# In the last units of an audio tower, a rounding constant moves from two VectorE operations to one of ScalarE and one of VectorE

## The diff under test

For units 56 to 62 the constant that rounding adds and subtracts is no longer made by `round_bits` and `round_magic`. ScalarE takes the absolute value of the scaled tile, times 2^22 (`round_size`, straight after `output` of the unit before), and VectorE limits it to between 1.5 and 6 times 2^22 (`round_limits`, in the place of `round_magic`). The constant is then no power of two times 1.5, but a number of the same size. Unit 63 keeps the old form.

```diff
+SIZED = 56
...
+            def round_size(row, q):
+                n = row.v * UNITS + q
+                act.wait_ge(scaled_done, n + 1)
+                wait(act, integer_done, n)
+                f(magic[:, :, :], scaled[:, :, :], ACT.Abs, scale=TWO_22).then_inc(size_done, 1)
...
-                on(centre, 56, 0, 1, 2, 3); on(copy_quant, 55); on(output, 55, 0, 1, 2, 3)
+                on(centre, 56, 0, 1, 2, 3); on(copy_quant, 55); on(output, 55, 0, 1, 2, 3); on(round_size, 56)
                 on(decay_squared, 60, (0, 0)); on(sigmoid, 61, 0); on(sigmoid, 62, 1, 0, 2); on(sigmoid, 63, 3)
                 on(decay_squared, 60, (0, 1)); on(centre, 57, 0, 1, 2, 3); on(copy_quant, 56)
-                on(output, 56, 0, 1, 2, 3); on(multiplier, 60, 0); on(sigmoid, 63, 1, 0, 2); on(sigmoid, 62, 3)
+                on(output, 56, 0, 1, 2, 3); on(round_size, 57); on(multiplier, 60, 0); on(sigmoid, 63, 1, 0, 2); on(sigmoid, 62, 3)
                 on(decay_ratio, 60, (0, 0)); on(centre, 58, 0, 1, 2, 3); on(copy_quant, 57)
-                on(output, 57, 0, 1, 2, 3); on(decay_squared, 60, (1, 0)); on(decay_ratio, 60, (0, 1))
+                on(output, 57, 0, 1, 2, 3); on(round_size, 58); on(decay_squared, 60, (1, 0)); on(decay_ratio, 60, (0, 1))
...
-                on(centre, 62, 0, 1, 2, 3); on(copy_quant, 61); on(output, 61, 0, 1, 2, 3)
+                on(centre, 62, 0, 1, 2, 3); on(copy_quant, 61); on(output, 61, 0, 1, 2, 3); on(round_size, 62)
...
+            def round_limits(row, q):
+                dve.wait_ge(size_done, row.v * UNITS + q - SIZED + 1)
+                v.tensor_scalar(magic[:, :, :], magic[:, :, :], 1.5 * TWO_22, 6.0 * TWO_22, ALU.max,
+                                ALU.min).then_inc(magic_done, 1)
...
-                on(stats2, 57, 1, 2); on(round_bits, 56); on(stats2, 57, 3); on(round_magic, 56)
+                on(stats2, 57, 1, 2); on(stats2, 57, 3); on(round_limits, 56)
...
-                on(stats2, 63, 0, 1, 2); on(round_bits, 62); on(stats2, 63, 3); on(round_magic, 62)
+                on(stats2, 63, 0, 1, 2); on(stats2, 63, 3); on(round_limits, 62)
```

More of the change, by code:

```diff
@@ L274, in program @@
         bits_done = sem("bits_done")
+        size_done = sem("size_done")
         magic_done = sem("magic_done")
@@ L837, in closing @@
                 on(decay_ratio, 56, (1, 1)); on(multiplier, 56, 1); on(sigmoid, 61, 2, 1, 3); on(sigmoid, 60, 2)
-                on(centre, 56, 0, 1, 2, 3); on(copy_quant, 55); on(output, 55, 0, 1, 2, 3)
+                on(centre, 56, 0, 1, 2, 3); on(copy_quant, 55); on(output, 55, 0, 1, 2, 3); on(round_size, 56)
                 on(decay_squared, 60, (0, 0)); on(sigmoid, 61, 0); on(sigmoid, 62, 1, 0, 2); on(sigmoid, 63, 3)
                 on(decay_squared, 60, (0, 1)); on(centre, 57, 0, 1, 2, 3); on(copy_quant, 56)
-                on(output, 56, 0, 1, 2, 3); on(multiplier, 60, 0); on(sigmoid, 63, 1, 0, 2); on(sigmoid, 62, 3)
+                on(output, 56, 0, 1, 2, 3); on(round_size, 57); on(multiplier, 60, 0); on(sigmoid, 63, 1, 0, 2); on(sigmoid, 62, 3)
                 on(decay_ratio, 60, (0, 0)); on(centre, 58, 0, 1, 2, 3); on(copy_quant, 57)
-                on(output, 57, 0, 1, 2, 3); on(decay_squared, 60, (1, 0)); on(decay_ratio, 60, (0, 1))
+                on(output, 57, 0, 1, 2, 3); on(round_size, 58); on(decay_squared, 60, (1, 0)); on(decay_ratio, 60, (0, 1))
                 on(decay_squared, 60, (1, 1)); on(centre, 59, 0, 1, 2, 3); on(copy_quant, 58)
-                on(decay_ratio, 60, (1, 0)); on(output, 58, 0, 1, 2, 3); on(decay_ratio, 60, (1, 1))
-                on(multiplier, 60, 1); on(centre, 60, 0, 1, 2, 3); on(copy_quant, 59); on(output, 59, 0, 1, 2, 3)
-                on(centre, 61, 0, 1, 2, 3); on(copy_quant, 60); on(output, 60, 0, 1, 2, 3)
-                on(centre, 62, 0, 1, 2, 3); on(copy_quant, 61); on(output, 61, 0, 1, 2, 3)
+                on(decay_ratio, 60, (1, 0)); on(output, 58, 0, 1, 2, 3); on(round_size, 59); on(decay_ratio, 60, (1, 1))
+                on(multiplier, 60, 1); on(centre, 60, 0, 1, 2, 3); on(copy_quant, 59); on(output, 59, 0, 1, 2, 3); on(round_size, 60)
+                on(centre, 61, 0, 1, 2, 3); on(copy_quant, 60); on(output, 60, 0, 1, 2, 3); on(round_size, 61)
+                on(centre, 62, 0, 1, 2, 3); on(copy_quant, 61); on(output, 61, 0, 1, 2, 3); on(round_size, 62)
                 on(centre, 63, 0, 1, 2, 3); on(copy_quant, 62); on(output, 62, 0, 1, 2, 3)
@@ L1255, in closing @@
                 on(block_pow, 57); on(block_factor, 57); on(recurrence, 59, 1); on(stats2, 58, 0, 1, 2)
-                on(round_bits, 57); on(stats2, 58, 3); on(round_magic, 57); on(stats2_joined, 58); on(round_add, 57)
+                on(stats2, 58, 3); on(round_limits, 57); on(stats2_joined, 58); on(round_add, 57)
                 on(recurrence_in, 60); on(round_subtract, 57); on(mean_and_var, 58); on(round_product, 57)
@@ L1259, in closing @@
                 on(recurrence, 60, 0); on(block_inverse, 58); on(recurrence_in, 61); on(block_pow, 58)
-                on(block_factor, 58); on(running_sum, 63, 1); on(stats2, 59, 0, 1, 2); on(round_bits, 58)
-                on(stats2, 59, 3); on(round_magic, 58); on(stats2_joined, 59); on(round_add, 58)
+                on(block_factor, 58); on(running_sum, 63, 1); on(stats2, 59, 0, 1, 2);
+                on(stats2, 59, 3); on(round_limits, 58); on(stats2_joined, 59); on(round_add, 58)
                 on(round_subtract, 58); on(mean_and_var, 59); on(round_product, 58); on(gated, 63)
@@ L1264, in closing @@
                 on(recurrence, 61, 0); on(block_pow, 59); on(block_factor, 59); on(recurrence, 61, 1)
-                on(stats2, 60, 0, 1, 2); on(round_bits, 59); on(stats2, 60, 3); on(round_magic, 59)
+                on(stats2, 60, 0, 1, 2); on(stats2, 60, 3); on(round_limits, 59)
                 on(stats2_joined, 60); on(round_add, 59); on(round_subtract, 59); on(mean_and_var, 60)
@@ L1268, in closing @@
                 on(block_max, 60); on(block_max_y, 60); on(block_inverse, 60); on(block_pow, 60)
-                on(block_factor, 60); on(recurrence, 62, 1); on(stats2, 61, 0, 1, 2); on(round_bits, 60)
-                on(stats2, 61, 3); on(round_magic, 60); on(stats2_joined, 61); on(round_add, 60)
+                on(block_factor, 60); on(recurrence, 62, 1); on(stats2, 61, 0, 1, 2);
+                on(stats2, 61, 3); on(round_limits, 60); on(stats2_joined, 61); on(round_add, 60)
                 on(round_subtract, 60); on(mean_and_var, 61); on(round_product, 60); on(block_max, 61)
                 on(block_max_y, 61); on(recurrence, 63, 0); on(block_inverse, 61); on(block_pow, 61)
-                on(block_factor, 61); on(recurrence, 63, 1); on(stats2, 62, 0, 1, 2); on(round_bits, 61)
-                on(stats2, 62, 3); on(round_magic, 61); on(stats2_joined, 62); on(round_add, 61)
+                on(block_factor, 61); on(recurrence, 63, 1); on(stats2, 62, 0, 1, 2);
+                on(stats2, 62, 3); on(round_limits, 61); on(stats2_joined, 62); on(round_add, 61)
                 on(round_subtract, 61); on(mean_and_var, 62); on(round_product, 61); on(block_max, 62)
                 on(block_max_y, 62); on(block_inverse, 62); on(block_pow, 62); on(block_factor, 62)
-                on(stats2, 63, 0, 1, 2); on(round_bits, 62); on(stats2, 63, 3); on(round_magic, 62)
+                on(stats2, 63, 0, 1, 2); on(stats2, 63, 3); on(round_limits, 62)
                 on(stats2_joined, 63); on(round_add, 62); on(round_subtract, 62); on(mean_and_var, 63)
```

## The computation

```python
def _fp4_round(a):
    e = jnp.clip(jnp.floor(jnp.log2(jnp.maximum(a, TINY))), 0.0, 2.0)
    step = jnp.exp2(e - 1.0)
    return jnp.round(a / step) * step
...
amax = jnp.max(jnp.abs(xb), axis=-1, keepdims=True)
e = jnp.floor(jnp.log2(jnp.maximum(amax, TINY)))
scale = jnp.where(amax > 0, jnp.exp2(e - 2.0), 1.0)
...
xs = xb / scale
q = jnp.sign(xs) * _fp4_round(jnp.clip(jnp.abs(xs), 0.0, FP4_MAX))
y = scale * (xs + jax.lax.stop_gradient(q - xs))
...
h = h + _L0_ffn_ref(_layernorm(h, axis=-1), ...)      # x_q @ w_q.T + bias
```

## Baseline

| | us |
|---|---|
| median of 3 runs | 1135.74 (1134.61 to 1138.9) |
| the profiled execution's own time | 1140.93 |
| its span | 1139.2 |
| busy in the span: PE | 1046.9 (92%) |
| busy: DVE (VectorE) | 1033.1 (91%) |
| busy: ACT (ScalarE) | 969.6 (85%) |
| busy: POOL (GpSimd) | 540.2 (47%) |

### Profiler output for the unedited kernel

How to read it: one execution, slowest core, us unless ns; L and a number is a source line. 1 busy time by engine, 2 the same in 40 slices (tenths; PEclk the granted TensorE clock), 3 DMA queues, 4 the chain that set the end, 5 groups by cost and what they waited for, 6 DMA issues and landing times.

```text
span 1139.2 us, 19033 instructions
## 1 busy us (share of the span) xinstructions
PE 1046.9 (92%) x6408; PEld 760.5 (67%) x6408; DVE 1033.1 (91%) x1988; ACT 969.6 (85%) x1480; POOL 540.2 (47%) x277
## 2 busy tenths in 40 slices
PE   5989999999999999999999999999999999996555
PEld 3656776777667767677677767776777677774444
DVE  2536999999999999999999999999999999999985
ACT  2478999999999899999999899999999899988523
POOL 0123554546455554555456554555456454644432
PEclk8898999999999999999999999999999999988676
DMA  1100011020111101020111011020111011101111
GB/s 44 50 7 26 19 42 36 29 65 19 60 35 60 35 25 54 26 69 18 61 35 60 18 36 60 23 65 25 61 34 55 23 36 35 35 19 33 34 34 51
DMA packets 49299, 44.17 MB, mean 39 GB/s; under 512 B 3504, under 2 KB 49203, under 8 KB 49203
## 3 DMA queue, kind: packets, MB, share of 16 engines
q1 hardware_dynamic: 49203, 42.95, 12.0%
HBM read 12.27 MB, written 30.67 MB: 38 GB/s over the span
## 4 chain that ended last, share of the span: by engine, by line
PE 57%; ACT 28%; issue 10%; DVE 4%; DMA 1%; POOL 0%; SPq 0%; ACTq 0%; DVEq 0%; POOLq 0%
PE work L514 14%; PE work L503 11%; PE hbank L479 8%; PE hbank L427 8%; PE work L528 5%; PE work L525 4%; ACT centred L722 4%; ACT L704 3%; ACT out_sb L749 3%; ACT quant_t L729 2%; ACT resid L674 2%; ACT ga L714 2%; PE hbank L472 2%; ACT ga L697 2%; ACT L714 2%
## 5 line engine op out<-in xcount | busy, mean ns | idle before, releaser
L1316 POOL TENSOR_TENSOR rstd<-var_eps,minus_half 117x4 f32<-117x4 f32 x64 | 121.5, 1898 | 341.2 <-DVE var_eps L1032 341.2
L514 PE MATMUL work<-normed,gate_w 128*128 128x468 f32 x512 | 247.1, 587 | 19.2 <-ACT gx L697 12.7
L503 PE MATMUL work<-frames_t,w_centred 128*128 128x468 f32 x512 | 239.8, 593 | 0.9 <-ACT frames_t L664 0.7
L1332 POOL TENSOR_TENSOR scaled<-centred,factor 117x1024 f32<-117x1024 f32 x63 | 171.3, 2719 | 82.6 <-DVE factor L1062 82.6
L1309 POOL TENSOR_TENSOR ratio<-cum 128x936 f32<-128x936 f32 x64 | 150.5, 2352 | 70.1 <-DVE cum L980 70.1
L525 PEld LDWEIGHTS work<-w_mean,frames_t 128*117 128x117 f32 x1024 | 138.7, 185 | 63.4 <-issue 62.1
L479 PE MATMUL hbank<-f_hi,quant_t 128*117 128x256 f32 x504 | 143.3, 318 | 13.7 <-ACT quant_t L729 13.1
L749 ACT ACTIVATE out_sb<-hbank,mean_out 117x256 f32<-117x256 f32 x256 | 109.3, 491 | 39.1 <-PE hbank L479 35.1
L528 PE MATMUL work<-inv_d_col,squares 128*117 128x1 f32 x1024 | 142.4, 243 | 0.0
L1295 POOL TENSOR_TENSOR rstd<-var,minus_half 117x4 f32<-117x4 f32 x64 | 93.2, 1456 | 90.7 <-DVE var L961 90.6
L503 PEld LDWEIGHTS work<-frames_t,w_centred 128*128 128x128 f32 x512 | 91.7, 197 | 63.3 <-issue 59.9
(11 more groups left out here) (134 smaller groups left out, 2232.6 us busy)
## 6 DMA issues: line engine op xcount, KB each, us to landing
out_dram<-out_sb SPq DMA_DIRECT2D x63, 468.0 KB
raw<-x_dram SPq DMA_DIRECT2D x15, 708.0 KB
raw<-x_dram SPq DMA_DIRECT2D x4, 177.0 KB
out_dram<-out_sb SPq DMA_DIRECT2D x4, 117.0 KB
ratio<-L_tok_W_dram SPq DMA_DIRECT2D x1, 256.0 KB, 2.7
rec<-L_ffn_weight_dram SPq DMA_DIRECT2D x1, 256.0 KB
gate_w<-L_attn_ig_w_dram SPq DMA_DIRECT2D x8, 4.0 KB, 1.9
gate_w<-L_attn_ag_w_dram SPq DMA_DIRECT2D x8, 4.0 KB, 1.6
```

The lines of the kernel that those rows point to most:

```text
L503: last = mm(o[:, 0:UNIT], w_centred[:, k, m * P:(m + 1) * P], frames_t[:, q % 2, :, 2 * k:2 * k + UNIT // 2], start=(k == 0), stop=(k == 1))
L514: mm(o[:, 0:UNIT], gate_w[:, g, k, :], normed[:, row.parity, k, u * UNIT:(u + 1) * UNIT], start=True, stop=True).then_inc(signal, 1)
L1316: g.tensor_tensor(rstd2[:, :], var_eps[:, :], minus_half[0:TILE, :], ALU.pow).then_inc(rstd2_done, 1)
L1332: g.tensor_tensor(scaled.rearrange("p t (b c) -> p (t b) c", c=BW), centred.rearrange("p t (b c) -> p (t b) c", c=BW), factor[:, :].unsque ...
```

## Timing with the edit

New time over old: 1.0079, so slower.

| | before | after |
|---|---|---|
| median, us (4 runs each) | 1135.67 (1134.61 to 1138.9) | 1145.93 (1143.61 to 1147.98) |
| ratio | | 1.0079, 95% interval 1.0057 to 1.0102 |
| span of the profiled execution, us | 1139.2 | 1146.2 |
| busy, ScalarE | 969.6 | 977.8 |
| busy, VectorE | 1033.1 | 1029.3 |

The kernel became slower. By the ratio that is 9.0 us (6.5 to 11.6); VectorE's work did shrink by about 4 us.

What follows compares the result with a forecast made beforehand. One chain through all engines was taken to bound the closing units. Delays of 4.6 and 2.5 us, less mask gains of 0.5 and 1.2, made 5.4 us slower than 1135.74: 1141.0 us, range 1134.5 to 1145.0.

Steps and rivals of the forecast that it cites:

- The wait in unit 56: ScalarE behind the output ending at 1024.2 us: 4.4 us waiting, 1.15 work, less 0.98 idle, so about 4.6 us later.
- The step that failed: From ScalarE's delay in unit 56 to the chain: centring of unit 57 and the copy behind it about 4.6 us later.
- Unit 57: Output ends 1042.1, scaling 1044.4, both slipping: about 1.3 us waiting plus 1.15 work, 2.5 us more before unit 58's centring.
- The absolute value's own cost: ScalarE's new operation on the scaled tile: about 1.15 us, estimated from 1.07 us for 936 elements.
- the table load feared for it: On ScalarE: at most 1.28 us more for each table load that Abs might need, outside the 5.4 us sum.
- The gain from the bit masks: VectorE's masks off the chain: 0.5 us together in units 58 to 60, 0.59 each in 61 and 62.
- The reason given for units 58 to 60: Scaling ends so late that the absolute value is ready about when the old constant was; only 0.5 us gained together.
- a likeliest case: Whole kernel: 1141.0 us, 5.4 us slower than before; chance of slower by over 0.5% given as 0.46.
- The way to the other side: ScalarE's waits in units 56 and 57 absorbed by VectorE's work, all masks counting: 4.1 us faster, 1131.6; no separate chance.

## Review

### Why the prediction was right in its direction and too small

**The main cause.** ScalarE takes its tasks strictly in order, and for units 56 and 57 the new task, the absolute value, is reached before GpSimd has made the tile that it reads. ScalarE stood idle for 3.88 and 1.32 us with gates, decay and the next centring behind it. With only this wait put into the kernel before, and no rounding changed, the closing units (from the start of unit 56's centring to the end) took 7.31 us more; with only the work and no wait 1.08 us more; the whole change took 8.34 us more. The new form in units 56 and 57 alone costs 8.22 us, in units 58 to 62 alone it gains 0.82 us. In whole runs the wait alone costs 5.1 us (2.8 to 7.4), the change 9.0 (6.5 to 11.6), and the work alone nothing that shows. The Trainium skill, PSUM — Partial Sum Buffer, section "Engine vs sequencer instructions", calls ScalarE's queue strict FIFO; the traces agree, as the sigmoids behind the waiting operation moved with it, by 4.53 us in unit 56.

**The wait in unit 56, said to delay ScalarE by 4.6 us: right for ScalarE itself, too small for the chain.** The forecast took an output that ends at 1024.2, a tile ready at 1028.6, 1.15 us of work, less 0.98 us of idle time. Measured from unit 56's centring, the next sigmoid table load came 4.53 us later than before (15.01 after it in place of 10.48). The wait was 3.88 and not 4.4 us only because the output ahead of it ended 0.56 us later (7.67 us behind the start of that centring, in place of 7.11); the tile was ready when it had been before. But the next centring came 5.89 us later.

**The step that failed: that delay was carried through unchanged.** The forecast let TensorE's gates keep their durations. But while ScalarE stood, it emptied no bank (part of the memory for TensorE's results), TensorE was idle for 4.37 us, and its granted clock was 0.50 when it went on: four gate records took 3.46 us, not 1.74, and ScalarE then waited 1.60 + 0.37 us for gates in place of 0.73. That is 1.24 us, nearly all of the missing 1.36. The wait of 1.60 us came in each of three kernels in which ScalarE stood (the change, the new form in units 56 and 57 alone, and the wait alone). With products that nothing reads put into TensorE's idle time, the gates took 1.81 us and the distance fell by 1.36 us, to 4.53 over the kernel before, which shows it.

**Unit 57, said to add 2.5 us: mis-sized in the same way.** Wait and work were 1.32 + 1.06 = 2.38 us, as forecast; the distance grew by 3.06. The last gate wait was 1.05 us in place of 0.18 before, as two gate records took 1.90 us at a granted clock of 0.50. With the new form in units 56 and 57 alone they took 1.02 us at 1.00, that wait was 0.18 again and the distance grew by only 2.19; with ScalarE's wait alone it was 1.06. So these 0.87 us come in some executions and not in others, and the bare wait and work are what holds. Why the clock fell in some and not in others is open.

**The absolute value's own cost, estimated at 1.15 us, and the table load feared for it.** It took 1.06 us in all units, and no table load stands ahead of any of the seven. The Trainium skill, ScalarE: Activation LUTs, section "Table sets: the hidden batching unit", says that abs is in every set as filler, and the traces agree: it ran with the sigmoid's table loaded (units 56 and 57), with exp's (58 and 59) and with sqrt's (60 to 62).

**The gain from the bit masks that VectorE no longer makes, said to be 0.5 us in units 58 to 60 and 0.59 in each of 61 and 62: too large.** From centring 58 to 63 the changed kernel gained 1.09 us, not 1.7, and lost 0.48 after that. The reason given for units 58 to 60, that the new constant would be ready no sooner than the old, did not hold: in each of them VectorE went from the statistics to the limits without idle time. What took the gain back in the last units is TensorE: where the mask had gone from the chain, the turn of the recurrence's result took 2.48 us in place of 2.14, since its records stay longer at the slow duration (in the changed kernel four of the eight groups of two took 0.51 to 0.63 us and four 0.38; before, at most two took longer than 0.45), and 0.59 became 0.25 a unit. ScalarE was not free of cost there either: in unit 59 its wait of 1.43 us and its work made the centring of unit 60 about 0.4 us late, which the next distance made good. In the last stretch, from centring 63 to the end, the granted clock was 0.50 after and 0.59 before. The later rise of the clock was seen in both kernels with the new form there (the change, and the new form in units 58 to 62 alone) and in neither of two with the old; so it goes with the shorter round. With products in TensorE's idle time the clock was still not equal in the two kernels, so why the rise comes later stays open.

**The sum.** Forecast 4.6 + 2.5 - 1.7 = 5.4 us; measured 5.89 + 3.06 - 1.09 + 0.48 = 8.34. With TensorE's idle time filled in both kernels the same terms were 4.53 + 2.52 - 2.44 - 0.53 = 4.08: the two delays are those of the forecast, and what lengthened them in the change itself is the clock. The gain at the end is flattered there, since 1.81 of the 2.44 us lie in one round in which only the changed kernel had a granted clock of 1.00. Whole runs: a likeliest case of 1141.0 us and a range up to 1145.0, against a median of 1145.93 and, by the ratio, 1.0079 x 1135.67 = 1144.6, so the upper end of the range was too low for the median. A slowdown of over 0.5% had been given a chance of 0.46, no more than no change at all (0.47). The way to the other side, ScalarE's waits being absorbed by VectorE's own work, did not come: VectorE was idle for 4.79 us ahead of unit 57's block maximum.

### What to carry to other kernels

Moving work to a less busy engine does not help if that engine's list reaches the task before its input exists: compare the end of the operation ahead of it with the moment the input is ready, unit by unit, since the same place in the list was 4 us too early for unit 56 and harmless from unit 58 on, where ScalarE still waited for up to 1.43 us but had nearly all of that time to spare. Where an engine with a bank to empty is held up, add to the delay what the waiting TensorE does next at the lower clock. And measure a change at the end of a kernel from a row just ahead of it: unit 56's centring started anywhere between 1010.2 and 1017.1 us in these traces, more than most effects here; the lists of tasks up to there are the same in all of them.

### What the runs showed of the hardware that was not expected

- An idle stretch of TensorE can cost twice: 4.37 us of idle time were followed by gates at 3.46 us for four records in place of 1.74, with a granted clock of 0.50. When 32 unread records filled most of it, the same gates took 1.81 us. But the length of the idle stretch alone does not tell: after 2.95 us of it two gate records took 1.02 us at a granted clock of 1.00, and after 2.60 and 2.01 us, in other executions, 1.90 us at 0.50.
- Taking 0.59 us of VectorE from a round of 13.94 us shortened it by only 0.25 (13.69 us between centrings 61 and 62): TensorE's turn in the same round grew by 0.34 us, from 2.14 to 2.48.
- 18 unread products of TensorE in each of its idle stretches made the closing units of the kernel before 2.25 us shorter (119.85 against 122.10 us), although no task that the result needs had changed; in whole runs that was not measurable (0.9984, 0.9958 to 1.001).
